# A label table of 16 rows, loaded into the label rows of the third row buffer

## What was changed

The table `y_t` shrinks from 32 rows (16 labels, the row of 2^-6, 15 of zeros) to the 16 label rows. It is loaded into partitions 112 to 127 in place of 64 to 95. Partitions 0 to 111 are cleared on the chip, half of the columns by VectorE and half by GpSimd (before: partitions 0 to 63), and then VectorE writes the row of 2^-6 into partition 96. The mask product reads partitions 96 to 127 in place of 0 to 95. The first gather into the third buffer skips indices beyond the last node, as later ones do, and so leaves partitions 112 to 127 alone.

```diff
-    MASK_ROWS = 96
-    Y_ROW = MASK_ROWS - y_t.shape[0]
+    OTHER_ROW = 96
...
-        yt = raw[:, SLOTS - 1, :].bitcast(BF16).rearrange("p (n two) -> p n two", two=2)[0:MASK_ROWS, :, 1]
+        yt = raw[:, SLOTS - 1, :].bitcast(BF16).rearrange("p (n two) -> p n two", two=2)[OTHER_ROW:P, :, 1]
...
-                sp.dma_start(raw[Y_ROW:MASK_ROWS, SLOTS - 1, :], y_t).then_inc(yt_loaded, 16)
+                sp.dma_start(raw[G:P, SLOTS - 1, :], y_t).then_inc(yt_loaded, 16)
...
-                        pe.wait_ge(labels_cleared, 2)
+                        pe.wait_ge(others_set, 1)
...
-                nc.vector.memset(raw[0:Y_ROW, SLOTS - 1, 0:N // 2], 0.0).then_inc(labels_cleared, 1)
+                nc.vector.memset(raw[0:G, SLOTS - 1, 0:N // 2], 0.0).then_inc(slot_cleared, 1)
+                v.wait_ge(slot_cleared, 2)
+                nc.vector.memset(raw[OTHER_ROW:OTHER_ROW + 1, SLOTS - 1, :], OTHER_ROOT).then_inc(others_set, 1)
...
-                nc.gpsimd.memset(raw[0:Y_ROW, SLOTS - 1, N // 2:N], 0.0).then_inc(labels_cleared, 1)
+                nc.gpsimd.memset(raw[0:G, SLOTS - 1, N // 2:N], 0.0).then_inc(slot_cleared, 1)
...
-                                                 **skipping(g >= SLOTS, HALVES * N - 1)).then_inc(raw_in[g % SLOTS][h], 16)
+                                                 **skipping(g >= SLOTS - 1, HALVES * N - 1)).then_inc(raw_in[g % SLOTS][h], 16)
...
-        y_t = np.zeros((32, N), y.dtype)
-        y_t[:y.shape[1]] = y_c.T
-        y_t[y.shape[1]] = OTHER_ROOT
-
...
-            "x_nodes": by_partition(x_c), "y_nodes": by_partition(y_c), "y_t": y_t,
+            "x_nodes": by_partition(x_c), "y_nodes": by_partition(y_c), "y_t": np.ascontiguousarray(y_c.T),
```

More of the change, by code:

```diff
@@ L190, in listed_path @@
         CONSTANTS = 18
-        labels_cleared = sem("labels_cleared")
+        slot_cleared = sem("slot_cleared")
+        others_set = sem("others_set")
         x_loaded = [sem(f"x_loaded{k}") for k in range(X_PIECES)]
```

## The computation

```python
# x: 5000 x 128; adj: 5000 x 5000, of zeros and ones; y: 5000 x 16, one-hot labels
h   = relu(layernorm(x))
a   = adj * (y @ y.T)                      # neighbours with the same label
a   = a / max(sum(abs(a), axis=1), 1e-12)
x   = x + 0.9 * (a @ h) + 0.1 * h0
h   = relu(layernorm(x))
x   = x + relu(concat([h, adj @ h], axis=1) @ weight + bias)
```

## Where the time went without the edit

| | before |
|---|---|
| measured time, median of 3 | 234.56 us |
| profiled execution, slowest core (core 5), span | 233.3 us |
| spans of the 8 cores | 228.0 to 233.3 us |
| TensorE / VectorE / ScalarE / GpSimd busy | 81% / 81% / 68% / 56% |
| moved by DMA | 59.67 MB, mean 256 GB/s |
| label table, issue to landing | 625.0 KB, 6.4 us |
| row gathers, issue to landing, median of 32 | 20.0 us |
| chain that ended last | DMA 34%, TensorE 31%, VectorE 14%, issue 11% |

### Its profile

The page is one execution under the profiler, slowest core; times in us unless marked ns, Lnnn a source line. Parts: engine busy times, 40 slices in busy tenths (PEclk is TensorE's granted clock), DMA queues, the critical chain, the costliest instruction groups (busy, mean ns, idle before and its releaser), DMA issues.

```text
span 233.3 us, 5489 instructions; the slowest of 8 cores (228.0 to 233.3 us)
## 1 busy us (share of the span) xinstructions
PE 187.9 (81%) x2011; PEld 149.2 (64%) x2011; DVE 187.9 (81%) x518; ACT 158.3 (68%) x297; POOL 131.8 (56%) x149
## 2 busy tenths in 40 slices
PE   0955995699999969999876878778769889889960
PEld 0312684488898857888756766567658677768540
DVE  3438799989999999789997779878799889538880
ACT  2019597989608967688866868668667888898210
POOL 8007571689895098987867584676854664220100
PEclk9985599799997999999999999999988999999955
DMA  5999999999999999999999999999999887520001
GB/s 133 309 295 315 305 319 320 331 308 286 357 251 363 298 307 274 292 325 281 291 334 253 304 281 260 293 264 297 282 265 281 258 279 260 187 105 0 3 24 40
DMA packets 8401, 59.67 MB, mean 256 GB/s; under 512 B 1580, under 2 KB 1837, under 8 KB 3730
## 3 DMA queue, kind: packets, MB, share of 16 engines
q0 software_dynamic: 5888, 42.10, 58.8%
q1 hardware_dynamic: 2482, 17.18, 23.9%
HBM read 64.24 MB, written 0.33 MB: 277 GB/s over the span
## 4 chain that ended last, share of the span: by engine, by line
DMA 34%; PE 31%; DVE 14%; issue 11%; POOL 5%; SPq 1%; ACT 1%; POOLq 0%; ACTq 0%
DMA raw<-adj_rows,half_index 18%; PE psum L462 10%; DMA raw<-at_own 8%; DMA x_all<-node_rows,index 8%; PE psum L369 7%; PE psum L446 5%; PE psum L358 5%; DVE junk L777 3%; PE psum L470 3%; POOL raw L988 2%; DVE row_hot L727 2%; DVE masked_own L695 2%; DVE stats L678 2%; POOL x L1008 1%; PE psum L525 1%
## 5 line engine op out<-in xcount | busy, mean ns | idle before, releaser
L594 ACT ACTIVATE masked<-psum,minus_one 125x448 fp8e4<-125x448 f32 x160 | 97.6, 634 | 28.7 <-PE psum L446 27.4
L462 PE MATMUL psum<-first,masked 125*128 125x257 f16 x640 | 100.2, 279 | 0.1
L777 DVE SCALAR_TENSOR_TENSOR junk<-raw 112x1250 fp8e4<-112x1250 f32 x64 | 94.5, 1484 | 2.8 <-DMA raw<-adj_rows,half_index 2.7
L446 PE MATMUL psum<-moving,raw 128*128 128x112 bf16 (+1 forms) x640 | 58.9, 216 | 20.5 <-issue 10.8
L446 PEld LDWEIGHTS psum<-moving,raw 128*128 128x128 bf16 (+1 forms) x640 | 47.2, 102 | 31.9 <-issue 13.6
L462 PEld LDWEIGHTS psum<-first,masked 125*128 125x128 fp8e4 x640 | 56.5, 100 | 5.7 <-ACT masked L594 0.3
L988 POOL DMA_INDIRECT raw<-adj_rows,half_index x32 | 40.1, 1252 | 16.8 <-PE psum L446 9.9
L1016 POOL TENSOR_TENSOR second<-wide,second 112x128 f16<-112x128 f32 x16 | 14.5, 904 | 41.9 <-ACT second L610 41.8
L369 PE MATMUL psum<-first,masked_own 125*128 125x128 f16 (+1 forms) x400 | 31.3, 234 | 1.4 <-POOL first L961 1.4
L369 PEld LDWEIGHTS psum<-first,masked_own 125*128 125x128 fp8e4 x400 | 27.0, 105 | 6.3 <-issue 3.0
L358 PE MATMUL psum<-raw 96*128 96x512 bf16 (+1 forms) x80 | 20.4, 351 | 7.2 <-DVE masked_own L695 7.2
(11 more groups left out here) (134 smaller groups left out, 206.5 us busy)
## 6 DMA issues: line engine op xcount, KB each, us to landing
ring<-at_own SPq DMA_DIRECT2D x5, 1562.5 KB, 22.8
raw<-at_own SPq DMA_DIRECT2D x2, 1562.5 KB, 29.6
x_all<-x_nodes SPq DMA_DIRECT2D x4, 640.0 KB, 19.9
at_keep<-at_own SPq DMA_DIRECT2D x1, 1562.5 KB, 13.5
raw<-y_t SPq DMA_DIRECT2D x1, 625.0 KB, 6.4
raw<-adj_rows,half_index POOLq DMA_INDIRECT x32, 20.0
x<-h_own SPq DMA_DIRECT2D x1, 320.0 KB, 40.3
ring<-y_nodes SPq DMA_DIRECT2D x1, 320.0 KB, 10.6
```

The lines of the kernel that those rows point to most:

```text
L446: last = nc.tensor.matmul(bank_of("group", n)[0:m, b * G:(b + 1) * G], raw16[:, g % SLOTS, j * ROWS:j * ROWS + m], moving[:, g % 2, :], st ...
L462: last = nc.tensor.matmul(sum_ps[g % 2][:, 0:SUM], masked[0:ROWS, n % MASKED, b * G:b * G + P], first[0:ROWS, j, :], start=j == 0, stop=j ...
L594: nc.scalar.activation(masked[0:ROWS, n % MASKED, 0:GROUP], bank_of("group", n)[0:ROWS, 0:GROUP], ACT.Relu, bias=minus_one[0:ROWS], satura ...
L777: nc.vector.scalar_tensor_tensor(out=junk[0:G, k % 2 * PART:(k % 2 + 1) * PART], in0=entries, scalar=1.0, in1=entries, op0=ALU.is_equal, o ...
```

## Forecast, written ahead of the run

Loads were taken to set the early pace, then TensorE and VectorE work, then gathers and TensorE in turns. Sum: 234.56 - 1.07 (first transfer) - 0.5 (third gather) + 0.1 (clear) = 233.1 us, range 231.5 to 234.9.

## Timing with the edit

The kernel now needs 3.5% more time.

The changed kernel took 244.5 us (median of 5, 242.85 to 249.69); the kernel before, run beside it, took 235.34 us (234.25 to 237.89). The ratio is 1.035, 95% interval 1.024 to 1.046: slower. The ratio leaves out executions in which a whole die ran long, so it is not quite the quotient of the medians.

The account below looks back on a forecast made before the run.

Parts of the forecast that it names:

- they stream the same columns, so their time stays: Mask matmuls: contracting over 32 rows in place of 96 was to leave their time unchanged.
- The rival that came true: TensorE-bound stretch, 48 to 66 us: lower clock, 0.79, makes 18 us 22.8, kernel about 238 us; slower had chance 0.12.
- The smaller table brought the first chunks earlier: First transfer: 0.32 MB less at 300 GB/s, so x and chunk loads land 1.07 us earlier, on the path.
- DMA moved 0.64 MB less, as summed: DMA traffic: 0.32 MB less in the first transfer and another 0.32 MB less in the third gather.
- The clear of 5,000 elements: VectorE, early: an added clear of 4.3 us, from 3.5 to 7.8 us, costing 0 to 0.2 us.
- the earlier x piece: Early loads: the x piece VectorE waits for comes near 7.7 us instead of 8.71.
- the smaller third gather: Third gather: 0.32 MB less, 1.07 us only where gathers set the pace, so half counted, 0.5 us.
- Gathers and TensorE were said to take turns in the chain: From 66 to 190 us: gathers and TensorE alternate in the chain, DMA share 0.98 to 1.00.
- The 1.5 us forecast: Whole kernel: 234.56 us falls to 233.1 us by the terms -1.07, -0.5 and +0.1.

## Review

### Why the prediction was wrong

**The main cause.** The kernel is slower because its mask matmuls contract over 32 rows instead of 96, and with them TensorE does not get its full clock back. The kernel before with that one edit took 246.01 us beside 235.4; the changed kernel with all 128 rows in the product took 233.67 us. The loss lies in the own tiles (the 40 tiles of a core's own columns, each a pair of mask matmuls and ten sums) from 43 us on. There a core that has fallen to the half clock (1.2 of 2.4 GHz) stays at it until 86 us, at 1.82 us a tile instead of 0.86. For the 23 tiles that are left this is 22 us (23 x 0.96). With 32 rows for the first 17 tiles only, the kernel took 232.32 us; with 32 rows for the other 23 only, 249.09 us. Every execution shows it. In the 23 executions of kernels with 32 or 64 rows under most of the mask's columns in the late tiles, the core with the lowest mean clock had 0.828 to 0.856. In 49 executions of kernels with 96 or 128 rows there, it had 0.900 or more.

**What stays open in it.** The products that kept the clock not only had more rows, they also began at partition 0 (0 to 95, 0 to 127); those that lost it began at 64 or 96. No run had 32 rows at partition 0, so the number of rows and the place where they begin are not told apart.

**Where it failed: "they stream the same columns, so their time stays".** This step read the price of a matmul off its columns and took the clock as given. The 32-row product changed the clock of everything on the engine, the 125-row sums included: 121 matmuls in the 18 us from 48 to 66 where there had been 261. It was off in a second, smaller way: at the full clock too a tile took 1.06 us instead of 0.86, 0.1 us more at each step between a 32-row matmul and a full one. That alone did not show in the time: with only the 113 narrow columns of each mask on 32 rows a tile still took 1.06 us, and the kernel took 234.68 us beside 235.46.

**The rival that came true was undersized.** The prediction named a lower clock as its strongest way to the other side, gave slower 0.12, and priced it at 238 us. The price used 0.79 for the 18 us from 48 to 66, the mean clock of the stretch before. But 0.79 was a mix of time at 0.50 and time at 1.00. A core that falls sits at 0.50, and it sat there for about 40 us, since the slow tiles themselves stretched the stage. The chance was too low as well. The clock of 0.79 from 23 to 48 us, ahead of the 1.00, stood in the rows that the prediction used, and should have raised the question what brings the clock back, before an edit to one third of that stage's time was called free.

**Why about 20 us of delay became 8.** On core 5 the last sums of the own tiles end at 87.5 us instead of 66.9, and the span grew by 7.9 us. Most of it was caught up in the gather stage, where TensorE had been waiting before. The idle time ahead of its matmuls on gathered rows (L446) is the first figure behind the second bar of these lines, 20.5 us before:

```profile
L446 PE MATMUL psum<-moving,raw 128*128 128x112 bf16 (+1 forms) x640 | 58.9, 216 | 20.5 <-issue 10.8 <-DMA raw<-adj_rows,half_index 7.2 <-ACT ring L644 2.1
```

And 7.1 us after:

```profile
L446 PE MATMUL psum<-moving,raw 128*128 128x112 bf16 (+1 forms) x640 | 58.2, 214 | 7.1 <-DMA raw<-adj_rows,half_index 3.0
```

That is 13 us of waiting less. So a delay of one engine ahead of a stage that the gathers share in setting does not pass through whole.

**Why the slowest cores decide.** Five cores did not fall to the half clock at 45 us in the profiled execution and ended at 221.3 to 230.2 us. The metric is the slowest core, and at least one core fell in every execution: the lowest mean clock was 0.831 to 0.838 in each of the five. The cores that fell were those on which TensorE had waited longest for VectorE just before: 1.62 to 1.82 us, against 0.43 to 0.95 on the others. No run changed that wait alone, so it goes with the fall and is not shown to cause it.

The five ended only a little earlier than cores of the kernel before usually do. Over 29 executions of that kernel the earliest core ended at 219.7 to 226.3 us, and all cores at 228.5 us in the mean; the cores of the changed kernel that kept their clock ended at 225.7 us in the mean. With 32 rows in the first 17 tiles only, where no core hung back and none fell between 41 and 66 us, the mean was 226.5 us. So most of the difference is there without any core hanging back. The likely source is the spared fall, which cost each core before 3 to 11 us at the half clock; that is argued, not tested.

**What was right, and worth little.** The smaller table brought the first chunks earlier: the first masking step began at 13.82 us instead of 15.20, and the chunk load in the chain ended 1.3 us earlier, where 1.07 had been worked out. DMA moved 0.64 MB less, as summed. The clear of 5,000 elements took 4.22 us, estimated at 4.3, but it began at 4.64 and not at 3.5 us, 1.1 us after the clear ahead of it. It ended at 8.86 instead of 7.8, and the x statistics behind it began at 8.89 us, 0.18 later than before. So the earlier x piece bought nothing there, and no run shows that it cost anything. The half of 1.07 us that was counted for the smaller third gather was not measured by itself. Gathers and TensorE were said to take turns in the chain from 66 us on; in the trace before they do so from 86 us, and until then it is mostly VectorE's work. What these parts are worth together is the run with 128 mask rows: 0.995 of the time before, interval 0.988 to 1.003. The 1.5 us forecast fits that interval, but so does no gain at all.

**The busy share hid the loss.** From 48 to 66 us core 5 was busy for 18.00 us of 18 before and after, at granted clocks of 1.00 and 0.50. The Trainium skill, page "TensorE: Matmul & The Clock Gate", section "Part 1: The HAM clock gate (the "warmup" mystery)", states that the gate between 1.2 and 2.4 GHz is set by how busy the engine has been of late. Here that holds only if busy is not read as the busy share of a profile. The same page of the Trainium skill, in its table "Why this matters for your kernels", has a matmul over 32 rows take the time of one over 128. By the chain at the full clock, the mask pair took 0.28 us on 96 and on 128 rows and 0.38 on 32, so where such a matmul stands between full ones, the measurement decides.

### What to carry to other kernels

A matmul over fewer rows is not free when it stands among full ones: it saves no columns, and it can keep the clock of the whole engine at half. Where the spare partitions can be zeros, as here, contract over all of them; then look at the granted clock of the stage and not at the busy share, core by core, since the slowest core is the time. And price a lost clock at its lower level for as long as the stage then lasts, not at the mean of a stretch that mixes both levels.

### What the runs showed of the hardware that was not expected

- Rows of zeros kept the clock. The 128-row product adds to the 32-row one only partitions 0 to 95, all zeros; with them every core was back at 1.00 by 27 us, without them none before 38 us. Whether the zeros count as rows, or the start at partition 0 does it, was not tested.
- 64 rows were no better than 32 (244.09 and 244.5 us), while with 96 and 128 a core that fell was back within 11 us.
- TensorE stayed at the half clock for about 40 us without a gap in its busy time (core 5, from 46 to 86 us, busy for 40.00 of 40). A core that was held there was back at 81 to 87 us, behind the last mask matmuls, when only fuller matmuls were left.
- A step between a matmul over 32 or 64 rows and one over 125 to 128 cost about 0.1 us at the full clock (0.28 to 0.38 and 0.58 to 0.68 us), and as much at the half clock (sums of 1.19 us against 1.08). What is lost there was not tested.
